# The last two v projections placed around the first turn of the maxima

**Profiler page.** The page is one execution under the profiler, slowest core; times in us unless marked ns, Lnnn a source line. Parts: engine busy times, 40 slices in busy tenths (PEclk is TensorE's granted clock), DMA queues, the critical chain, the costliest instruction groups (busy, mean ns, idle before and its releaser), DMA issues.

```text
span 209.8 us, 4853 instructions; the slowest of 8 cores (208.7 to 209.8 us)
## 1 busy us (share of the span) xinstructions
PE 202.4 (97%) x1869; PEld 161.0 (77%) x1869; DVE 165.8 (79%) x332; ACT 150.2 (72%) x313; POOL 38.0 (18%) x58
## 2 busy tenths in 40 slices
PE   8799998999999999999999999999999999999994
PEld 8798886554454544444468999998999999999993
DVE  2496899789999899984956898886898788978552
ACT  2473425788889899898833988985888888888550
POOL 8126980000000441508002004100000000000000
PEclk9999999999999999999999999999999999999999
DMA  5873275749910005001400066666256566000001
GB/s 128 263 250 117 108 312 216 314 150 252 331 75 3 0 3 175 27 3 41 162 0 3 2 202 203 202 183 187 58 178 217 189 200 200 0 3 0 0 3 50
DMA packets 7079, 26.27 MB, mean 125 GB/s; under 512 B 1384, under 2 KB 3312, under 8 KB 5008
## 3 DMA queue, kind: packets, MB, share of 16 engines
q1 hardware_dynamic: 7056, 25.96, 37.8%
HBM read 19.98 MB, written 0.26 MB: 97 GB/s over the span
## 4 chain that ended last, share of the span: by engine, by line
PE 85%; ACT 5%; DVE 4%; DMA 3%; issue 1%; SPq 1%; DVEq 0%
PE psum L1338 22%; PE psum L1358 22%; PE psum L1244 13%; PE psum L1058 9%; PE psum L1120 8%; PE psum L1231 7%; ACT prob L611 3%; DMA wk_raw<-in_wk 3%; DVE mx L758 1%; PE psum L1135 1%; ACT o_sb L601 1%; PE psum L1188 1%; PE psum L1150 1%; DVE divided L821 1%; PE psum L1388 1%
## 5 line engine op out<-in xcount | busy, mean ns | idle before, releaser
L758 DVE TENSOR_REDUCE mx<-psum 128x2 f32<-128x800 f32 (+2 forms) x64 | 61.4, 989 | 7.2 <-PE psum L1120 6.7
L611 ACT ACTIVATE prob<-psum 128x512 f32<-128x512 f32 (+1 forms) x112 | 57.3, 570 | 10.1 <-PE psum L1231 7.7
L885 DVE TENSOR_TENSOR w_lo<-w_raw,w_hi 128x512 fp32r<-128x512 f32 x56 | 38.4, 686 | 12.1 <-ACT w_hi L595 12.0
L595 ACT ACTIVATE w_hi<-w_raw 128x512 fp32r<-128x512 f32 x64 | 40.4, 631 | 0.0
L1358 PE MATMUL psum<-w_hi,h_hi 128*128 128x256 f32 x128 | 36.1, 282 | 0.0
L1358 PE MATMUL psum<-w_hi,h_lo 128*128 128x256 f32 x128 | 35.9, 281 | 0.0
L1358 PE MATMUL psum<-w_lo,h_hi 128*128 128x256 f32 x128 | 35.8, 280 | 0.0
L1244 PE MATMUL psum<-prob,v_sb 128*17 128x256 f32 (+1 forms) x416 | 35.1, 385 | 0.5
L1338 PE MATMUL psum<-xT_hi,w_hi 128*128 128x256 f32 x128 | 33.2, 282 | 0.1
L656 ACT ACTIVATE r_sb<-psum,cols_c 128x256 f32<-128x256 f32 x64 | 30.3, 474 | 4.1 <-PE psum L1338 2.9
L1338 PE MATMUL psum<-xT_hi,w_lo 128*128 128x256 f32 x128 | 32.9, 280 | 0.0
(11 more groups left out here) (175 smaller groups left out, 271.2 us busy)
## 6 DMA issues: line engine op xcount, KB each, us to landing
w_raw<-in_W SPq DMA_DIRECT2D x16, 1024.0 KB, 6.0
k_st<-kp_hi SPq DMA_DIRECT2D x14, 200.2 KB, 2.2
k_st<-kp_lo SPq DMA_DIRECT2D x7, 200.2 KB, 2.3
ctx_raw<-in_ctxT SPq DMA_DIRECT2D x2, 400.0 KB, 8.6
q_st<-qp_hi SPq DMA_DIRECT2D x4, 128.0 KB, 2.1
ctx_raw<-in_ctxT SPq DMA_DIRECT2D x1, 402.0 KB, 6.1
ctx_raw<-in_ctxT SPq DMA_DIRECT2D x1, 399.0 KB, 9.7
k_st<-kp_hi SPq DMA_DIRECT2D x6, 50.0 KB, 1.8
```

The source lines that it names most:

```text
L595: eng.activation(dst, raw, ACT.Copy).then_inc(S_("we_hi"), 1)
L611: eng.activation(prob[gs % PR][0:r, 0:len(tiles), h, :], score_bank(gs, h)[0:r, 0:S * len(tiles)] .rearrange("p (n s) -> p n s", s=S), ACT ...
L758: eng.tensor_reduce(mx2[:, g % 2, st, :, c], slot_of(item).rearrange("p (h t) -> p h t", h=HG)[:, :, 0:real_width(c)], AX.X, ALU.max).then ...
L885: eng.tensor_tensor(dst, raw, hi.bitcast(fp32), ALU.subtract).then_inc(S_("we_lo"), 1)
```

**Old kernel.**

| what | us |
|---|---|
| device time, median of 3 | 211.84 |
| device time of the profiled execution | 211.67 |
| its span, slowest core | 209.8 |
| TensorE matmul, busy | 202.4 (97%) |
| VectorE, busy | 165.8 (79%) |
| ScalarE, busy | 150.2 (72%) |
| TensorE's share of the chain that ended last | 85% |

**Task.**

```python
# x: (4, 512, 256), ctx: (4, 1601, 256), 16 heads of 16, all fp32
n = layernorm(x)
q, k, v = n @ wq + bq, ctx @ wk + bk, ctx @ wv + bv
attn = softmax(q @ k.T / 4) @ v                 # for each head
x = x + tanh(g_xattn) * (attn @ wo + bo)
y = layernorm(x)
gates = entmax_1.5(y @ Wr + br)                 # 8 experts
out = sum_e gates[:, e] * (relu(y @ W1[e] + b1[e]) @ W2[e] + b2[e])
x = x + tanh(g_ffn) * out
```

**Modification.** The odd tile v6 is projected ahead of the first turn and the pair v5 behind it, ahead of the last two units of the prologue. v6 waits until bank 7's last user, k(1,3), has been evicted and its low part made; v5 waits for v6's eviction, since both use bank 7. ScalarE evicts v6 behind v4, ahead of the first exponentials, and v5 behind the exponentials of step 0. In attention TensorE waits for v5's eviction at step 2, as before.

```diff
--- before.py
+++ after.py
@@ -173,7 +173,7 @@
         JOBS = [("x",), ("k", 0, 0), ("k", 1, 0), ("q",), ("k", 0, 1), ("v", 0), ("v", 1), ("k", 0, 2), ("k", 0, 3),
                 ("k", 1, 1), ("k", 1, 2), ("k", 1, 3), ("v", 2), ("v", 3), ("v", 4), ("v", 6), ("v", 5)]
         NJ = len(JOBS)
-        LATE_V = {0: ("v", 6), 1: ("v", 5)}
+        END_V = (("v", 6), ("v", 5))
         RING = 4
         job_at = {job: i for i, job in enumerate(JOBS)}
 
@@ -205,7 +205,7 @@
             eng.wait_ge(S_(f"q_in{m}"), 16 * NB)
 
         def ring_bank(job):
-            if job in LATE_V.values():
+            if job in END_V:
                 return pv_acc
             return bank[4 + job_at[job] % RING]
 
@@ -585,6 +585,7 @@
                 eng.activation(wr_hi[:, :, :], wr_raw[:, :, :], ACT.Copy).then_inc(S_("wr_hi"), 1)
                 for n in range(2, 5):
                     evacuate(("v", n))
+                evacuate(END_V[0])
 
                 def expert_hi(e, q):
                     dst, raw = hi_piece(e, q)
@@ -612,8 +613,8 @@
                                            score_bank(gs, h)[0:r, 0:S * len(tiles)]
                                            .rearrange("p (n s) -> p n s", s=S), ACT.Exp, scale=float(DK) ** -0.5)\
                                .then_inc(S_("exp_made"), 1)
-                        if gs in LATE_V:
-                            evacuate(LATE_V[gs])
+                        if gs == 0:
+                            evacuate(END_V[1])
                         if g and step == LAG_V - 1:
                             copy_output(g - 1)
                         if g >= W_FIRST and step in W_STEPS and piece < PIECES:
@@ -1063,7 +1064,11 @@
                 def project(job):
                     at = job_at[job]
                     dst = ring_bank(job)
-                    if job in LATE_V.values():
+                    if job == END_V[0]:
+                        in_bank = [j for j, other in enumerate(JOBS[:at]) if ring_bank(other) is pv_acc][-1]
+                        eng.wait_ge(S_("proj_read"), in_bank + 1)
+                        wait_low(eng, JOBS[in_bank])
+                    elif job == END_V[1]:
                         eng.wait_ge(S_("proj_read"), at)
                     elif at >= RING:
                         eng.wait_ge(S_("proj_read"), at - RING + 1)
@@ -1217,7 +1222,9 @@
                 unit_at(1, 0)
                 project(("v", 4))
                 unit_at(1, 1)
+                project(END_V[0])
                 turn_max(0)
+                project(END_V[1])
                 unit_at(1, 2)
                 unit_at(1, 3)
 
@@ -1278,16 +1285,14 @@
                     eng.wait_ge(S_("last_lo"), i + 1)
                     project_out(KT - 1, i, 1, 0).then_inc(S_("o_projected"), 1)
 
-                eng.wait_ge(S_("proj_read"), NJ - len(LATE_V))
+                eng.wait_ge(S_("proj_read"), NJ - len(END_V))
                 for gs in range(NG * STEPS):
                     g, step = divmod(gs, STEPS)
                     if step == 0:
 
                         eng.wait_ge(S_("slot_read"), pos_of["turn", g] + 1)
                     scores(gs)
-                    if gs in LATE_V:
-                        project(LATE_V[gs])
-                    if gs == max(LATE_V) + 1:
+                    if gs == LAG_V:
                         eng.wait_ge(S_("proj_read"), NJ)
                     for item in ITEMS[g][step][0]:
                         MAKE[item[0]](*item[1:])
```

**After the run.** Change in run time: +0.59%.

The kernel after took 213.07 us, the median of 20 executions (211.88 to 213.82), against 211.78 us before: a ratio of 1.0059, 95% interval [1.0047, 1.0071]. That is 1.29 us slower, clear of noise and outside the range of 211.2 to 212.7 us. A few executions of the kernel before and of one experiment took about 234 us, with cores of one die at a mean clock as low as 0.82; the ratios and the counts of core spans leave them out.

A forecast was written before the change was run, and what follows sets the result against it. The prediction took TensorE to set the end, with VectorE's reductions close behind, and the clock as full. A lag carried to the end gave 211.84 + 0.25 = 212.1 us, with a range of 211.2 to 212.7 us.

The forecast's parts named there:

- The TensorE clock is granted in full, so only waits can be won: Whole kernel: TensorE has its full clock and no matmul is added or taken away, so only waits can shorten the time.
- wait in the first steps for slots and exponentials: First steps of attention: without v work there, TensorE waits for slots and exponentials instead, lagging 0.3 us by its third step.
- the odd tile fills the gap ahead of the turn: Ahead of the first turn: the odd tile runs from 31.9 to about 32.7 us in TensorE's 0.53 us gap.
- the pair waits for the odd tile's eviction: Behind the turn: the pair waits until about 33.3 us, leaves the second gap without useful work and ends near 34.95 us.
- the units start 1.7 us later: Behind the pair: units 2 and 3 start 1.7 us later than at 33.23 us.
- the lag is about 0.3 us by step 3: Attention: TensorE lags by 0.3 us at its third step, then is busy without a gap and carries the lag to the end.
- about 0.4 us on VectorE: VectorE's next six maxima: they start 1.6 us later, run through 1.18 us of former idle time, and end about 0.4 us late.
- the 0.61 us wait for the pair's eviction: First steps of attention: TensorE's 0.61 us wait behind the pair for its eviction is no longer there.
- The hope for the other side: Around the turn: with slots free earlier or the pair right behind the turn, gaps and wait are partly won, giving 211.2 us.
- 0.93 us of gaps: Around the first turn: TensorE idles 0.53 us ahead of it and 0.40 us behind it, both for VectorE.

**Why the prediction was wrong.**

- **The main cause was not in it.** The measured 1.29 us are, for all but about 0.2 us, a lower granted clock. With the pair moved out of attention's first steps TensorE idles there in pieces of 0.74 and 0.22 us, and behind them the clock of some cores stands at 1.2 GHz in place of 2.4 GHz: for about 3.4 us on the slowest core (0.61 and 0.54 as the means of two windows of 2 us), and 51 of 160 core spans have the same mean clock of 0.992. Such a core ends at 210.9 us instead of 209.6 us, and the slowest of eight cores is measured, so 19 of 20 executions pay. The proof is the kernel after with 12 matmuls on zeros in the 0.74 us gap: no useful work starts earlier, no core's clock falls (none of 80 core spans), and it took 211.96 us in place of 213.07 us. The 213.07 us were not measured beside the experiments, but there the kernel with 4 such matmuls in another gap and the 0.74 us one left open took 212.88 us, with the low clock on 9 of 32 core spans.
- **"The TensorE clock is granted in full, so only waits can be won": this step failed.** It was true of the kernel before, and taken as if it were a constant. The prediction itself had TensorE wait in the first steps for slots and exponentials, with no v work to cover them, and priced that idle time only as a lag. The range of 211.2 to 212.7 us held no term for the clock.
- **The order of the work was foreseen, the path of the lag only in part.** The prediction said that the odd tile fills the gap ahead of the turn, that the pair waits for the odd tile's eviction, that the units start 1.7 us later, and that the lag is about 0.3 us by step 3. On core 2, whose clock was full in both kernels, the units started 1.6 us later, counted from the last unit ahead of the turn, and the first weighing of v starts 7.00 us after the last unit ahead of the turn before (31.44 to 38.44 us) and 7.25 us after it now (31.24 to 38.49 us): 0.25 us. The size agrees, but the prediction had no terms that add up to it: the only late term that it worked out was about 0.4 us on VectorE, where 0.25 us were measured; it took the 0.61 us wait for the pair's eviction as gone and named waits for slots and exponentials in its place without a size. That eviction is still in the chain, 0.49 us on ScalarE between exponentials for which the scores of step 2 wait, and these scores already start 0.25 us late. So the small sum is right in part by luck. The kernel with 12 matmuls on zeros in the gap, which keeps that order and the full clock, took 211.96 us against 211.77 us on the same chip, and the one execution of the kernel after without a drop took 211.88 us, against a forecast of 212.1 us. The interval of the kernel with 12 matmuls on zeros, 0.9998 to 1.0029, leaves open whether the lag alone is a loss.
- **The hope for the other side** was that 0.93 us of gaps and the 0.61 us wait would be won in part. With the odd tile ahead of the turn and the pair left in step 1 the kernel took 211.55 us against 211.77 us (ratio 0.9991, interval 0.998 to 1.0002): at most a small gain, as TensorE then waited 0.63 us for VectorE's reductions ahead of the next unit.
- **It is the cover by the v jobs that counts, not lateness.** With the v jobs left at their old places but 15 of their 18 matmuls left out, the units were as early as ever, and the kernel still took 212.95 us against 211.77 us: 50 of 72 core spans had a low clock.
- The Trainium skill, "TensorE: Matmul & The Clock Gate", section "A second HAM failure mode: psum-queue depth-cycling", tells of short idle pieces between groups of matmuls that make the clock swing between its two levels. The traces here agree in kind: behind idle pieces of 0.74 and 0.22 us the clock goes from 1.00 to 0.50 and then back to 1.00, here a single time.

What stays open is which cores are hit. In the profiled execution of the kernel after, cores 0 and 1 have the same idle pieces, 0.74 and 0.21 or 0.22 us, and only core 1 drops. Nor is idle time alone the measure: with the pair put back in step 1 TensorE is busy 3.05 of 4 us, against 2.97 of 4 us in the kernel after; its waits of 0.32 and 0.63 us lie a little earlier, with the pair's 12 matmuls right behind, and no core drops. Whether the place of the idle pieces, the length of the longest or the kind of matmul around them decides was not separated.

**What to carry to other kernels.**

Work that covers the start of a software pipeline is worth more than its own time: before moving it, list the idle pieces that will be left on TensorE and ask what the clock does with them, since waits that left a lag of 0.25 us by themselves cost 1.3 us more behind them on each core whose clock fell. On several cores a loss that hits each core in a third of the executions is paid nearly always (0.68 to the eighth power is 0.05, as if the cores were independent; 1 of 20 was seen). If the move is wanted all the same, a dozen matmuls on zeros in the 0.74 us gap kept the clock here, at no cost that these runs show. The pair's eviction ahead of exponentials that TensorE waits for, 0.49 us, is a candidate to move next; no run here tried it.

**What the runs showed of the hardware.**

- Idle pieces well under a microsecond (0.74 and 0.22 us), between stretches of steady work, were enough for the granted clock to fall to 0.50 on some cores. On the slowest core of the kernel after it fell when TensorE was busy again, and stayed low for about 3.4 us although it was busy. Eight weighing matmuls took 1.05 us there in place of 0.63 us.
- The clock of the kernel before falls now and then too: 2 of 176 core spans show 0.992, in executions of 213.22 and 213.62 us.
- Drops by kernel: none of 80 core spans with the 0.74 us gap filled, 51 of 160 with it open, 9 of 32 with it open and a shorter gap filled, 50 of 72 with the v jobs cut short, where 39 fell to a mean of about 0.984 instead of 0.992 and lost 2.35 us instead of 1.3 us. The sum of idle time alone does not order them: with the pair back in step 1 none of 64 dropped at 3.05 of 4 us busy.
